# Six of the twenty copies of transposed probabilities per head, moved from VectorE to ScalarE

## The diff under test

A new test, `on_act`, picks the groups whose copy falls into a step in which VectorE sums up a tile. Their copy from pT to Pt is issued by ScalarE, ahead of that step's exponentials, and left out of VectorE's program. These are the copies in steps 7, 11, 14, 17, 19 and 21 (the next head's step 1) of a head: groups 5, 9, 12, 15, 17 and 19, four of them 1,024 and two 512 wide. The data and the semaphore counts stay the same.

```diff
+        def on_act(n):
+
+            return ends_tile(n - 2) and groups[n - 2][3] > 1
+
...
             for n in range(NGRP + 3):
                 if side_job(n):
                     side_copy(side_job(n))
+                if 0 <= n - 2 < NGRP and on_act(n - 2):
+                    width = groups[n - 2][4]
+                    sca.wait_ge(c_t, n - 1)
+                    sca.activation(Pt[n % 2][:, 0:width], pT[:].bitcast(BF16)[:, 0:width],
+                                   AF.Copy).then_inc(c_te, 1)
                 if n < NGRP:
                     h, t, g, G, width, tile = groups[n]
                     c = col(n)
...
-                if 0 <= n - 2 < NGRP:
+                if 0 <= n - 2 < NGRP and not on_act(n - 2):
                     width = groups[n - 2][4]
                     vec.wait_ge(c_t, n - 1)
                     vec.tensor_copy(Pt[n % 2][:, 0:width],
```

## What the kernel has to compute

```python
q = jnp.concatenate([q_nope, q_pe], axis=-1)          # 128 + 64 per head
k = jnp.concatenate([k_nope, k_rope], axis=-1)
scores = jnp.einsum('bqhd,bkhd->bhqk', q, k) * scale
scores = jnp.where(causal[None, None], scores, -jnp.inf)
probs = jax.nn.softmax(scores.astype(jnp.float32), axis=-1).astype(q.dtype)
out = jnp.einsum('bhqk,bkhd->bqhd', probs, v)
out = out.reshape(bs, seq_len, NH * D_V)
return out @ wo.T
```

## Where the time went without the edit

| what | value |
|---|---|
| time, median of 3 runs | 2859.38 us (2857.45 to 2860.02) |
| the profiled execution's own time | 2855.62 us |
| its span, slowest core | 2854.5 us (cores 2846.4 to 2854.5) |
| granted TensorE clock, all cores | 0.993 to 0.994 |
| TensorE (PE) matmul busy | 2747.2 us (96%) |
| VectorE (DVE) busy | 1348.6 us (47%) |
| ScalarE (ACT) busy | 801.9 us (28%) |
| chain of waits that ended last, by engine | PE 89%, DVE 5%, issue 3%, DMA 1%, ACT 1% |
| share of that chain in the copy at line 878 | 1% |
| PE idle ahead of the transposes of line 782, whole span | 31.5 us, of which 30.3 us until the copy of line 878 |

### Profiler output for the unedited kernel

One profiled execution on the slowest core, in us unless ns is written; L12 is line 12 of the kernel. 1 busy time (PEld: TensorE's weight loads), 2 busy tenths in 40 slices (PEclk: granted clock), 3 DMA queues, 4 the chain that ended last, 5 costly groups with the idle time before them and its releaser, 6 DMA issues.

```text
span 2854.5 us, 49150 instructions; the slowest of 8 cores (2846.4 to 2854.5 us)
## 1 busy us (share of the span) xinstructions
PE 2747.2 (96%) x18296; PEld 1490.9 (52%) x18296; DVE 1348.6 (47%) x2557; ACT 801.9 (28%) x1570; POOL 110.5 (4%) x211
## 2 busy tenths in 40 slices
PE   6999989999999999899999999999999999999997
PEld 4754436667676766544444444444444444444442
DVE  4342428888888888835798321302112031211216
ACT  2434106676766667603200000000000000000002
POOL 1100000000000000000000000000000000000000
PEclk9999999999999999999999999999999999999999
DMA  9744353500001010063555444444444444444412
GB/s 155 127 82 79 78 107 51 93 17 12 19 11 20 11 20 7 1 173 79 107 126 108 75 74 74 77 80 80 74 74 74 78 80 79 74 74 74 77 27 118
DMA packets 50083, 203.24 MB, mean 71 GB/s; under 512 B 5888, under 2 KB 18176, under 8 KB 33408
## 3 DMA queue, kind: packets, MB, share of 16 engines
q0 software_dynamic: 34752, 161.53, 33.1%
q1 hardware_dynamic: 15104, 38.57, 4.1%
HBM read 346.90 MB, written 14.68 MB: 127 GB/s over the span
## 4 chain that ended last, share of the span: by engine, by line
PE 89%; DVE 5%; issue 3%; DMA 1%; ACT 1%; SPq 0%; DVEq 0%; POOL 0%; ACTq 0%; POOLq 0%
PE pg L1086 17%; PE pu L1086 17%; PE pd L1104 16%; PE pkvA L329 4%; PE pSC L749 4%; PE pTC L782 4%; PE pSC L751 4%; PE pBC L728 4%; PE pOC L795 4%; PE pBC L720 4%; PE pd L1068 4%; PE pkvA L382 3%; PE pkvA L422 3%; DVE Pt L878 1%; DMA W<-xz 1%
## 5 line engine op out<-in xcount | busy, mean ns | idle before, releaser
L1086 PE MATMUL pg<-x1T,W 128*128 128x512 bf16 x2304 | 520.8, 379 | 1.7 <-ACT x1T L1120 1.7
L1086 PE MATMUL pu<-x1T,W 128*128 128x512 bf16 x2304 | 520.8, 379 | 0.0
L1104 PE MATMUL pd<-W,OH 128*128 128x512 bf16 x2304 | 500.6, 379 | 5.3 <-DVE xs L1230 5.3
L1245 DVE TENSOR_TENSOR OH<-gs,pu 128x512 bf16<-128x512 bf16 x144 | 99.0, 687 | 738.0 <-PE pu L1086 729.9
L1137 ACT ACTIVATE gs<-pg 128x512 bf16<-128x512 f32 x144 | 86.0, 597 | 1261.5 <-PE pg L1086 1261.4
L868 DVE TENSOR_REDUCE nmx<-pSC 128x1 f32<-128x1024 f32 x320 | 356.4, 1114 | 86.0 <-PE pSC L751 65.2
L1104 PEld LDWEIGHTS pd<-W,OH 128*128 128x128 bf16 x2304 | 223.9, 98 | 280.5 <-issue 13.5
L1086 PEld LDWEIGHTS pg<-x1T,W 128*128 128x128 bf16 x2304 | 225.3, 98 | 273.2 <-issue 1.9
L1086 PEld LDWEIGHTS pu<-x1T,W 128*128 128x128 bf16 x2304 | 225.4, 98 | 271.6
L836 ACT ACTIVATE P<-pSC,nmx 128x1024 bf16<-128x1024 f32 x320 | 328.2, 1026 | 82.2 <-DVE nmx L868 81.1
L1227 DVE TENSOR_TENSOR xs<-xs,pd 128x512 f32<-128x512 f32 x256 | 175.4, 687 | 255.8 <-PE pd L1104 255.8
(11 more groups left out here) (172 smaller groups left out, 2077.1 us busy)
## 6 DMA issues: line engine op xcount, KB each, us to landing
W<-wgu POOLq DMA_DIRECT2D x72, 1024.0 KB, 8.5
W<-wdn POOLq DMA_DIRECT2D x36, 1024.0 KB, 8.4
W<-xz POOLq DMA_DIRECT2D x24, 512.0 KB, 9.7
W<-wo POOLq DMA_DIRECT2D x4, 2048.0 KB, 35.8
xs<-xr SPq DMA_DIRECT2D x8, 1024.0 KB, 15.0
stg<-rw SPq DMA_DIRECT2D x16, 512.0 KB, 5.3
out<-xs SPq DMA_DIRECT2D x8, 1024.0 KB, 3.9
W<-wqd POOLq DMA_DIRECT2D x12, 512.0 KB, 6.1
```

The costliest lines, as they stand in the source:

```text
L1086: mm = ten.matmul(bank[:], gu(gi)[:, o:o + 128], x1T[:, dc * TOK + tt * 512:dc * TOK + tt * 512 + 512], start=(dc == 0), stop=(dc == NDC - 1))
L1104: mm = ten.matmul(pd(n), OH[:, o:o + 128], wd(u)[:, ic * 512:ic * 512 + 512], start=(ic == 0), stop=(ic == 7))
```

## Timing with the edit

New time over old: 0.9944, so faster.

With the change the kernel takes 2842.15 us (median of 4 runs, 2841.71 to 2842.75), against 2858.41 us before (4 runs, 2856.29 to 2860.02): ratio 0.9944, 95% interval 0.9926 to 0.9961, that is 16 us faster (11 to 21 us). The forecast was 2851 us; the measured time lies at the lower edge of its range. All ratios and ranges of times here leave out the few runs over 2950 us, in which some cores had a granted clock of 0.82 to 0.96 in place of 0.99; the kernel before had such runs too.

What follows compares the result with a forecast made beforehand. TensorE was taken to set the pace in attention, with some 30 us of waits for VectorE's copies as ceiling. Gains of 6 us in 15 heads and 3 us in the last, less 1 us, gave 2851 us, between 2842 and 2861 us.

Steps and rivals of the forecast that it cites:

- The ceiling: Attention: TensorE waits for VectorE's copies only some 30 us in all, so nothing above about 30 us can come back.
- In steps with a build VectorE's lag costs TensorE nothing.: Steps of a head with a build: VectorE's lag costs TensorE nothing, so nothing is gained there.
- The two smaller waits at the end of a head: End of a middle head: TensorE's waits of 0.23 and 0.41 us mostly turn into waits for ScalarE.
- The size of the added work: ScalarE, per head: the six moved copies add some 5.5 us, at 1.01 us for a 1,024-wide one.
- The wait of 0.90 us should shrink.: End of a middle head: TensorE's longest wait, 0.90 us, should shrink, since the row maxima come earlier.
- The sum: Attention: 0.4 us per head, 6 us for 15 heads, plus 3 us in the last, less 1 us: 8 us gained.
- The 3 us of the last head: Last head: 3 us gained, since VectorE is the slowest engine there and ScalarE has room.
- the new short waits: New short waits brought by the change: 1 us taken off the gain for them.
- The way to the other side: Attention: TensorE waits for late ScalarE exponentials, 0.2 us in each of 96 steps: 2870 us; slower by over 0.2%: 0.14.

## Afterwards

### Why the prediction was right in direction and half the size

The main cause of the outcome: a head has 20 steps, counted from 0, each for one group of keys, and in six of them VectorE had a copy to do beside the weights and sums of tiles. It lagged behind there, and what it delivered next came late. TensorE felt this in five steps, numbers 13 and 16 to 19: mostly its transposes had to wait for the next copy out of the single buffer pT, and in step 17 the scores after it had to wait for exponentials that followed late row maxima. Taking the six copies off VectorE removed 0.82 us per head in 15 heads and 2.5 us in the last. The cause is shown by four runs. With VectorE's six copies cut to 64 columns and nothing given to ScalarE the kernel was 13.7 us faster (ratio 0.9952). With only the three copies of the end of the head moved (groups 12, 15 and 17) it was 10 us faster, and with only the other three (groups 5, 9 and 19), the same load, 4.6 us. With six copies moved out of the steps just before, it was 8.6 us slower, and step 13 kept its 2.50 us. Which single copy acts at which step was not run one by one; that group 9 is the one behind step 13 is read from the order of the trace.

- **The ceiling: TensorE waits for VectorE's copies only some 30 us in all, and little above that can come back.** It held, but it was read too low. It came from the idle time in the matmul rows (30.3 us), and a matmul row counts as busy until the modelled end of its last matmul. In the weight loads the same transposes waited 54.8 us before and 45.1 us after. This includes unavoidable gaps of the stream, but it shows 9.7 us less where the matmul rows show 7.1 us, and it shows waits that the matmul rows don't have at all. In the one head that was read, the waits in steps 16, 17 and 19 were 0.37, 0.72 and 1.21 us, not 0.23, 0.41 and 0.90 us, and steps 13 and 18 had 0.19 and 0.28 us. The Trainium skill, page "Perfetto Trace Analysis", section "Identifying the Most-Contended Engine", says that the busy share of the matmuls is not a good measure of how near TensorE is to its peak, as matmuls are pipelined, and that the weight loads' share is to be used, beside the share of peak arithmetic. The trace agrees: in step 13 the weight loads show 0.19 us of waiting and the matmul rows none.
- **"In steps with a build VectorE's lag costs TensorE nothing."** This step failed. A build is the side job that makes keys or values of the next head, in steps 0 to 15. Step 13 has one and fell from 2.50 to 2.27 us, 3.5 us over 15 heads, and it fell just so when only the copies of groups 5, 9 and 19 were moved. For the other fifteen steps with a build it held: together they are the same within 0.07 us in all kernels, though VectorE's lag shrank in some of them too.
- **The two smaller waits at the end of a head mostly turn into waits for ScalarE.** This failed too. The one of 0.23 us, in step 16, went. The one of 0.41 us, in step 17, neither went nor changed hands: it was 0.47 us after, still for VectorE's copy, and the step became 0.16 us shorter because the next scores no longer waited for late exponentials. The matmul rows name ScalarE's copies only twice, 0.8 us in all, but they hide a short wait here too: in step 18, which the prediction had not counted, the transposes of the head that was read wait 0.24 us for ScalarE's copy where they had waited 0.28 us for VectorE's. With that copy cut short on VectorE and none on ScalarE they did not wait, and the step took 1.84 us in place of 1.91 us. So the wait for ScalarE is real but costs 0.07 us per head, and step 18 was still 0.10 us shorter than before. The size of the added work was right: ScalarE's six copies took 5.3 us per head, where some 5.5 us were counted.
- **"The wait of 0.90 us should shrink."** Right: the transposes of step 19 wait 0.60 us in the matmul row of the same head, and step 19 fell by 0.24 us.
- **The sum, 0.4 us per head and 3 us in the last head, less 1 us.** The term per head was mis-sized: it is 0.82 us, 12.4 us instead of 6 us. The 3 us of the last head were 2.5 us, and the new short waits for which 1 us was taken off did not come. That the time still fell inside the range, by 0.15 us, is luck: the gain was twice the one forecast.
- **The way to the other side, exponentials and copies late on ScalarE so that TensorE waits for them,** was not what this choice of steps meets, but it is real. With the copies moved one step earlier one of them stood behind ScalarE's 1.01 us copy of the outputs, and TensorE waited 1.66 us for it in the head that was read. It also waited for exponentials ahead of scores, 8.8 us in 16 places, and the kernel was slower than before.

### What to carry to other kernels

Before moving work off an engine that isn't the slowest, mark the steps in which its lag reaches the slowest one; here only work taken from the step in which that lag arises counted, and the load of the receiving engine counted in that very step, not on average. Read TensorE's waits in the rows of its weight loads and in the length of its steps, from start to start: here short waits were hidden in the matmul rows, which showed 7 us less of waiting where the kernel gained 16 us. In a chain with a single buffer between transposes and copies, look at what each engine does ahead of the copy: here it was a tile's sum on VectorE, and with another choice of steps a copy of outputs on ScalarE.

### What was not expected of the hardware

A wait of about 0.2 us of TensorE left no trace in its matmul rows: at step 13 the weight loads show 0.19 us and the step is 0.21 us longer than the same step without that wait (900.85 to 903.33 against 894.04 to 896.31), while the matmul row shows none. And a bf16 copy out of PSUM of 1,024 columns costs ScalarE 1021 ns, half as much again as the 688 ns of VectorE, so that moving it adds work in all (84 us of copies on ScalarE, 64 of 1021 ns and 32 of 594 ns, for 57 us less in VectorE's rows of copies, 202.9 us before and 145.5 us after) and still pays. The busy times of the whole engines moved by less, 68.9 us more and 45.5 us less: neighbouring instructions of an engine overlap by some 0.1 us in these rows (ScalarE's copy from 891.30 ends at 892.32, the exponentials after it start at 892.21), and busy time counts an overlap once.
